# Per-engine step orders split into first turns, middle and end, with a rearranged prologue, in a fused decoder layer plus grouped attention

### What does this kernel compute?

```python
# layer 0: attentions with 16 heads of 16
ln = layernorm(x, ln1_s, ln1_b)
q, k, v = split(ln @ w_qkv + b_qkv)
x = x + merge(attention(q, k, v, ltor_mask)) @ w_ao + b_ao          # "S"
q = layernorm(x, ln2_s, ln2_b) @ w_q + b_q
k, v = split(ctx @ w_kv + b_kv)
x = x + merge(attention(q, k, v, cross_mask)) @ w_co + b_co         # "C"
x = x + gelu(layernorm(x, ln3_s, ln3_b) @ w1 + b1) @ w2 + b2        # "M", 1024 hidden
# attention: scores * mask - 10000 * (1 - mask), softmax
# layer 1: 32 query heads, 8 key heads of 8                          "G"
q, k, v = x @ Wq + bq, ctx @ Wk + bk, ctx @ Wv + bv
x = layernorm(gqa(q, k, v, additive mask) @ Wo + bo + x) * gamma + beta
```

### What was edited?

Each engine gets three lists: one for the first turns (in it, tiles 0 and 1), one repeated turns - 3 times, one for the end. A step's tile is now its count so far. On VectorE only the two S value buffers are zeroed ahead of the first step, the four others ahead of `RB`; `masked_keys("S")` comes behind the first step, and `BO` behind the first scores that follow `RB`. ScalarE issues seven loads fewer (SyncE has them) and runs one exponential on a constant before its steps. SyncE's order of loads is another. In TensorE's first list `ET1`, `V0G`, `V0C`, `V0S` and `V1C` come early and `KP0G` behind `PO0S00`; lists and parts of lists left out below differ from those of before by shifts of neighbouring steps.

```diff
@@ -50,50 +50,110 @@
-PE_ORDER = """
-OP1S' QP0G' V1G' SC0G0' LN01 KP1C' ET0 SC0G1' LN12' KP0S QP1C' QP0S SC1C0' PT0G00' PT0G01' ET1 KP0G PT0G10'
-SC0S0 V0C PO0G0' PT0G11' PT1C00' PO0G1' PT1C10' PO1C00' PO1C10' V0S CT0G' CT1C' KP0C PT0S10 OP1C' PT0S00 PO0S10
-PO0S00 OP0G' CT0S LN13' OP0S H10' H11' V1C H12' H13' LN02 Y10' QP0C Y11' SC0C0 Y12' Y13' V0G XT1' QP1G' PT0C10
-LN11 SC1G0' PT0C00 PO0C10 PO0C00 SC1G1' QP1S CT0C KP1S OP0C PT1G00' PT1G01' V1S PO1G0' SC1S0 LN03 KP1G PT1G10'
-H02 H01 H00 PT1G11' H03 PT1S10 PO1G1' PT1S00 CT1G' PO1S10 PO1S00 OP1G' Y00 Y01 Y02 Y03 CT1S XT0
-"""
...
-DVE_ORDER = """
-PO1S00' PO1S10' ST01 Y0' OP1S' ST12' SC0G01' SC0G00' MX0G01' SC0G11' SC0G10' MX0G00' MX0G10' SC1C00' SC1C10'
...
-SP_ORDER = """
-LC0 SR0' LE1 LX0 LX1 LE0 LC1 LG0 SR1' LG1
-"""
+PE_ORDERS = ("""
+LN01 ET1 ET0 KP0S QP0S SC0S0 V0G V0C V0S V1C PT0S10 PT0S00 PO0S10 PO0S00 KP0G CT0S LN11 OP0S KP0C QP1S LN02 QP0C
+SC0C0 KP1S V1S SC1S0 PT0C10 PT0C00 PO0C10 PO0C00 KP1G CT0C OP0C PT1S10 LN03 H01 H00 PT1S00 H03 H02 PO1S00 PO1S10
+Y00 Y01 Y02 Y03 CT1S XT0 OP1S QP0G V1G SC0G0 ET0 LN01 KP1C LN12 SC0G1 QP1C KP0S ET1 V0C SC1C0 PT0G00 PT0G01 QP0S
+PT0G10 KP0G PO0G0 PT0G11 SC0S0 PT1C00 PO0G1 PT1C10 PO1C00 PO1C10 V0S CT0G CT1C KP0C PT0S10 OP1C PT0S00 PO0S10
+PO0S00 OP0G CT0S LN13 OP0S H10 H11 V1C H12 LN02 H13 Y10 QP0C Y11 SC0C0 Y12 Y13 V0G XT1 QP1G PT0C10 LN11 SC1G0
+PT0C00 PO0C10 PO0C00 SC1G1 QP1S CT0C KP1S OP0C PT1G00 PT1G01 V1S PO1G0 SC1S0 LN03 PT1G10 KP1G H02 H01 H00 PT1G11
+H03 PT1S10 PO1G1 PT1S00 CT1G PO1S10 PO1S00 OP1G Y00 Y01 Y02 Y03 CT1S XT0
+""", """
...
+""", """
+OP1S QP0G V1G SC0G0 LN01 KP1C QP0S ET0 SC0G1 LN12 KP0S QP1C ET1 PT0G00 SC1C0 PT0G01 KP0G V0C PT0G10 PO0G0 SC0S0
+PT0G11 PT1C00 PO0G1 PT1C10 PO1C00 PO1C10 V0S CT0G CT1C KP0C PT0S10 OP1C PT0S00 PO0S10 PO0S00 OP0G CT0S LN13 OP0S
+H10 H11 V1C H12 LN02 H13 Y10 QP0C Y11 SC0C0 Y12 Y13 V0G XT1 QP1G PT0C10 LN11 SC1G0 PT0C00 PO0C10 PO0C00 SC1G1
+QP1S CT0C KP1S OP0C PT1G00 PT1G01 V1S PO1G0 SC1S0 LN03 KP1G PT1G10 H00 H01 H02 PT1G11 H03 PT1S10 PO1G1 PT1S00
+CT1G PO1S10 PO1S00 OP1G Y00 Y01 Y02 Y03 CT1S XT0 OP1S QP0G SC0G0 V1G KP1C SC0G1 LN12 QP1C PT0G00 SC1C0 PT0G01
+PT0G10 PO0G0 PT0G11 PT1C00 PO0G1 PT1C10 PO1C00 PO1C10 CT0G CT1C OP1C OP0G LN13 H10 H11 H12 H13 Y10 Y11 Y12 Y13
+XT1 QP1G SC1G0 SC1G1 PT1G01 PT1G00 PO1G0 PT1G10 PT1G11 PO1G1 CT1G OP1G
+""")
...
+ACT_ORDERS = ("""
+Z01 LN01 ET0 ET1 KP0S QP0S V0C V0S V0G V1C PT0S10 PT0S00 Z11 CT0S KP0G LN11 Z02 LN02 KP0C QP0C QP1S KP1S V1S
+PT0C10 PT0C00 CT0C KP1G Z03 LN03 PT1S10 H01 H00 PT1S00 GE00 H03 GE01 H02 GE02 GE03 Z01 CT1S XT0 QP0G Z12 V1G ET0
...
+DVE_ORDERS = ("""
+ST01 SC0S10 SC0S00 ST01 MX0S10 MX0S00 ST11 PO0S10 PO0S00 OP0S ST02 SC0C10 SC0C00 MX0C10 MX0C00 SC1S10 PO0C10
+PO0C00 MX1S10 OP0C ST03 SC1S00 MX1S00 H00 GE00 H01 H03 GE01 PO1S10 H02 GE02 GE03 PO1S00 Y0 OP1S ST12 SC0G01
...
+SP_ORDERS = ("""
+LE1 LE0 LX0 LC1 LE0 LG0 LC0 LX1 SR0 LX0 LC0 LG1 LE1 LX1 LG0 LG1 LC1 SR1
+""", """
+LC0 SR0 LE1 LX0 LX1 LE0 LC1 LG0 SR1 LG1
+""", """
+LX1 SR0 LE1 LC0 LG0 SR1 SR0 LE0 LC1 SR1 LG1 LX0
+""")
...
-def program(order, turns, **before):
...
+def program(orders, turns, **before):
+
+
+
+    first, middle, last = ([parse(word) for word in order.split()] for order in orders)
+    steps, count = [], {}
+    for step in first + middle * (turns - 3) + last:
+        steps.append((step, count.get(step, 0)))
+        count[step] = count.get(step, 0) + 1
+    assert set(count.values()) == {turns}
     for kind, once in before.items():
         at = [step[0] for step, tile in steps].index(kind)
         steps.insert(at, ((once, 0), 0))
@@ -141,14 +201,16 @@
 
 def build(nc, io, out):
     turns = io["x"].shape[0] * SEQ // (NSTREAM * TOK)
-    PE = program(PE_ORDER, turns, SC="RB", PT="BO")
-    DVE = program(DVE_ORDER, turns, SC="RB", MX="BO")
-    ACTS, POOL, SP = (program(order, turns) for order in (ACT_ORDER, POOL_ORDER, SP_ORDER))
+    PE = program(PE_ORDERS, turns, SC="RB", PT="BO")
+    DVE = program(DVE_ORDERS, turns, SC="RB")
+    masks = DVE.index((("RB", 0), 0)) + 1
+    DVE.insert(next(n for n in range(masks, len(DVE)) if DVE[n][0][0] != "SC"), (("BO", 0), 0))
+    ACTS, POOL, SP = (program(order, turns) for order in (ACT_ORDERS, POOL_ORDERS, SP_ORDERS))
     JOBS = [(step, tile, job, taker) for step, tile in PE for job, taker in jobs_of(step)]
     BANK = {entry[:3]: n % RING for n, entry in enumerate(JOBS)}
     SCORES = [(step, tile) for step, tile in PE if step[0] == "SC"]
-    FIRST = {"DVE SC": DVE.index(next(e for e in DVE if e[0][0] == "RB")),
-             "DVE MX": DVE.index(next(e for e in DVE if e[0][0] == "BO")),
+    FIRST = {"DVE RB": DVE.index(next(e for e in DVE if e[0][0] == "RB")),
+             "DVE BO": DVE.index(next(e for e in DVE if e[0][0] == "BO")),
              "POOL SC": POOL.index(next(e for e in POOL if e[0][0] == "SC"))}
 
     with ExitStack() as ctx:
@@ -195,6 +257,7 @@
         gamma = sb("gamma", D)
         beta = sb("beta", D)
         ident = sb("ident", P)
+        first_exp = sb("first_exp", 1)
         ones1 = sb("ones1", P)
         neghalf = sb("neghalf", SUB)
         onehot = {2: sb("onehot2", 4, 2), 4: sb("onehot4", 4, 4)}
@@ -327,31 +390,43 @@
             def weight(name, tile, dram):
                 sp.dma_start(tile, rows(dram)).then_inc(s_load[name], 16)
 
+            def column(name, tile, src):
+                sp.dma_start(tile[:], column_of(src), allow_slow_non_contiguous=True).then_inc(s_load[name], 16)
+
+            def spread(name, tile, src):
+                sp.dma_start(tile[:], row_of(src).broadcast_to([P, src.shape[0]])).then_inc(s_load[name], 16)
+
             load(xin, x_v, x_loaded, 0, 0)
             weight("w_qkv", w_qkv[:], io["w_qkv"])
             load(xin, x_v, x_loaded, 1, 0)
             for h in range(BPS):
                 sp.dma_start(mask_s[h * SEQ:(h + 1) * SEQ, :], io["mask_s"][0, 0]).then_inc(s_load["mask_s"], 16)
+            load(ein, e_v, e_loaded, 0, 0)
             weight("w_ao", w_ao[:], io["w_ao"])
-            load(ein, e_v, e_loaded, 0, 0)
+            load(ein, e_v, e_loaded, 1, 0)
             weight("w_co", w_co[:], io["w_co"])
+            weight("w_kv", w_kv[:], io["w_kv"])
             weight("g_o", g_o[:], io["Wo"])
             weight("g_q", g_qn, io["Wq"])
-            load(mask_c, mc_v, mc_loaded, 0, 0)
-            load(ein, e_v, e_loaded, 1, 0)
-            weight("w_kv", w_kv[:], io["w_kv"])
-            weight("w_q", w_q[:], io["w_q"])
-            load(mask_c, mc_v, mc_loaded, 1, 0)
+            for a, name in (("S", "b_ao"), ("C", "b_co"), ("G", "bo")):
+                spread(f"rows_{a}", row_o[a], io[name])
             for r in range(2):
                 weight("g_k", g_k[:, :, 64 * r:64 * r + 64], io["Wk"])
             weight("g_v", g_v[:], io["Wv"])
+            weight("w_q", w_q[:], io["w_q"])
+            load(mask_c, mc_v, mc_loaded, 0, 0)
+            load(mask_c, mc_v, mc_loaded, 1, 0)
+            column("cols_2", col_ln[2][0], io["ln2_s"])
+            column("cols_2", col_ln[2][1], io["ln2_b"])
+            column("cols_3", col_ln[3][0], io["ln3_s"])
+            column("cols_3", col_ln[3][1], io["ln3_b"])
+            weight("w_1", w_1[:], io["w_1"])
+            weight("w_2", w_2[:], io["w_2"])
+            spread("rows_M", row_o["M"], io["b2"])
             load(mask_g, mg_v, mg_loaded, 0, 0)
             load(mask_g, mg_v, mg_loaded, 1, 0)
-            weight("w_1", w_1[:], io["w_1"])
-            weight("w_2", w_2[:], io["w_2"])
-            for name, tile, src in (("rows_M", row_o["M"], io["b2"]), ("gamma_beta", gamma, io["gamma"]),
-                                    ("gamma_beta", beta, io["beta"])):
-                sp.dma_start(tile[:], row_of(src).broadcast_to([P, src.shape[0]])).then_inc(s_load[name], 16)
+            spread("gamma_beta", gamma, io["gamma"])
+            spread("gamma_beta", beta, io["beta"])
 
             for step, tile in SP:
                 kind, s = step[:2]
@@ -399,13 +474,9 @@
             column("cols_C", col_q["C"], io["b_q"])
             column("cols_C", col_k["C"], io["b_kv"][0:D])
             column("cols_M", col_1, io["b1"])
-            spread("rows_S", row_o["S"], io["b_ao"])
-            spread("rows_C", row_o["C"], io["b_co"])
-            spread("rows_G", row_o["G"], io["bo"])
-            column("cols_2", col_ln[2][0], io["ln2_s"])
-            column("cols_2", col_ln[2][1], io["ln2_b"])
-            column("cols_3", col_ln[3][0], io["ln3_s"])
-            column("cols_3", col_ln[3][1], io["ln3_b"])
+
+            act.wait_ge(s_const, 1)
+            nc.scalar.activation(first_exp[:], ones1[:, 0:1], ACT.Exp)
 
             seen = set()
 
@@ -464,7 +535,7 @@
                     a = step[2]
                     d, n = HD[a], VPAIRS[a]
                     if tile == 0:
-                        act.wait_ge(s_zeroed, 1 + 3 * s + "SCG".index(a))
+                        act.wait_ge(s_zeroed, 1 + 2 * "SCG".index(a) + s)
                     wait(act, filled, s, step, tile, "v")
```

(103 more changed lines are left out.)

### What does the profiler show before the change?

How to read it: one execution, slowest core, us unless ns; L and a number is a source line. 1 busy time by engine, 2 the same in 40 slices (tenths; PEclk the granted TensorE clock), 3 DMA queues, 4 the chain that set the end, 5 groups by cost and what they waited for, 6 DMA issues and landing times.

```text
span 1051.5 us, 28550 instructions
## 1 busy us (share of the span) xinstructions
PE 965.9 (92%) x12382; PEld 834.9 (79%) x12382; DVE 733.3 (70%) x1064; ACT 596.6 (57%) x1265; POOL 388.1 (37%) x447
## 2 busy tenths in 40 slices
PE   4567999999999999999999999999999999997874
PEld 3456798888988898888889898888889898886653
DVE  3525695887768695878768695879678795858262
ACT  2225567466567567566657566657658566653331
POOL 1123334245443434254433435153523445242201
PEclk9778999999999999999999999999999999998685
DMA  9000000011001000001001000101001000000000
GB/s 266 4 2 23 22 7 2 2 36 37 2 1 37 22 18 1 9 29 38 1 2 37 21 18 2 37 3 36 1 2 37 22 17 2 15 11 2 11 1 11
DMA packets 30710, 22.27 MB, mean 21 GB/s; under 512 B 14455, under 2 KB 29818, under 8 KB 30586
## 3 DMA queue, kind: packets, MB, share of 16 engines
q1 hardware_dynamic: 26384, 20.03, 6.3%
q10 hardware_dynamic: 4202, 0.41, 0.3%
HBM read 16.24 MB, written 4.19 MB: 19 GB/s over the span
## 4 chain that ended last, share of the span: by engine, by line
PE 87%; DVE 5%; ACT 4%; issue 2%; ACTq 1%; POOL 1%; POOLq 0%; DVEq 0%
PE ring L787 26%; PE ring L909 12%; PE ring L893 11%; PE ring L936 11%; PE ring L920 9%; PE ring L861 7%; PE ring L778 6%; PE scores L882 6%; DVE su L698 1%; DVE mx L697 1%; ACT su L478 1%; DVE su L688 1%; ACTq L384 1%; DVE xr L726 1%; ACT cT L424 1%
## 5 line engine op out<-in xcount | busy, mean ns | idle before, releaser
L478 ACT ACTIVATE su<-ring 128x512 f32<-128x512 f32 x256 | 137.9, 604 | 81.3 <-PE ring L893 79.9
L698 DVE TENSOR_TENSOR su<-su,mx 128x1024 f32<-128x1024 f32 x128 | 178.5, 1394 | 4.4
L697 DVE TENSOR_REDUCE mx<-su 128x16 f32<-128x1024 f32 x128 | 154.8, 1209 | 3.0 <-POOL su L580 2.7
L893 PE MATMUL ring<-ident,su 128*128 128x128 f32 x1024 | 139.2, 285 | 18.7 <-DVE su L698 18.3
L559 POOL TENSOR_SCALAR negm<-mv 128x2 f32<-128x2 f32 x64 | 14.7, 229 | 366.6 <-DVE mv L675 365.0
L893 PEld LDWEIGHTS ring<-ident,su 128*128 128x128 f32 x1024 | 120.8, 146 | 32.5 <-DVE su L698 21.5
L580 POOL TENSOR_TENSOR su<-su,off_c 128x1024 f32<-128x1024 f32 x32 | 82.9, 2612 | 151.5 <-DVE su L688 151.5
L787 PE MATMUL ring<-zT,w 128*128 128x256 f32 x512 | 118.6, 386 | 1.5 <-ACT zT L441 1.1
L936 PE MATMUL ring<-w,su 128*128 128x256 f32 x512 | 116.5, 381 | 0.2 <-DVE su L742 0.2
L580 POOL TENSOR_TENSOR su<-su,off_s 128x1024 f32<-128x1024 f32 x32 | 82.0, 2581 | 89.8 <-DVE su L688 89.8
L787 PEld LDWEIGHTS ring<-zT,w 128*128 128x128 f32 x512 | 97.0, 193 | 16.1 <-ACT zT L441 1.5
(11 more groups left out here) (155 smaller groups left out, 1824.6 us busy)
## 6 DMA issues: line engine op xcount, KB each, us to landing
xin<-in_x SPq DMA_DIRECT2D x16, 256.0 KB, 3.2
ein<-in_ctx SPq DMA_DIRECT2D x16, 256.0 KB, 3.3
out<-res SPq DMA_DIRECT2D x16, 256.0 KB, 3.3
w<-in_L_xattn_w SPq DMA_DIRECT2D x2, 1024.0 KB, 11.0
mask_c<-in_mask_Bx1xSxS_ff SPq DMA_DIRECT2D x16, 64.0 KB, 2.2
mask_g<-in_mask_Bx1xSxS_ff SPq DMA_DIRECT2D x16, 64.0 KB, 3.2
w_qkv<-in_L_xattn_w_qkv SPq DMA_DIRECT2D x1, 768.0 KB, 5.6
w_kv<-in_L_xattn_w_kv SPq DMA_DIRECT2D x1, 512.0 KB, 8.5
```

The costliest lines, as they stand in the source:

```text
L478: nc.scalar.activation(su[s][:, SLOT[step[2:]], n * 512:(n + 1) * 512], bank(step, tile, f"p{n}")[:], ACT.Exp).then_inc(by_act[s].sem, 1)
L697: link(dve.tensor_reduce(top, v, AX.X, ALU.max))
L698: dve.tensor_tensor(v, v, top.unsqueeze(2).to_broadcast([P, 16, SEQ]), ALU.subtract).then_inc(shifted[s].sem, 1)
L893: last = nc.tensor.transpose(b[:, c * P:(c + 1) * P], su[s][:, SLOT[step[2:]], lo:lo + P], ident[:])
```

### What were the times without the change?

| what | value |
|---|---|
| median time | 1055.15 us |
| profiled execution: time, span | 1053.29 us, 1051.5 us |
| busy share of PE, DVE, ACT, POOL | 92%, 70%, 57%, 37% |
| PE share of the chain that ended last | 87% |
| TensorE busy from 0 to 110 us | 67.9 us (sum of the 10 us windows) |
| TensorE busy from 940 us to the end | 79.7 us of 112 us (sum of the windows) |
| the two first xin loads, issue to landing | 5.0 us (median) |
| all loads of the prologue | 7.08 MB in the first 40 us |

### What was predicted before the run?

TensorE bounds the long middle (148.28 of 150 us busy); prologue 5, KP0G 5, stream 1's self steps 3 and drain 1 sum to minus 14 us, from 1055.15 to about 1041 us, eight times in ten 1032 to 1049.

### Did it help?

Change in run time: -1.6%.

| | before | after |
|---|---|---|
| median | 1053.99 us (4 runs, 1052.07 to 1055.5) | 1037.72 us (4 runs, 1034.77 to 1038.7) |
| ratio, 95% interval | | 0.9842 [0.9814, 0.987] |
| profiled execution: time, span | 1053.29 us, 1051.5 us | 1034.77 us, 1033.0 us |
| `Y` results on VectorE (the sum behind a tile's MLP, 16 in all): first, last | 120.8, 1007.4 us | 104.3, 991.0 us |

The change takes 16.3 us of the median, 1.6%. The profiled execution after is the fastest of its four, so its span overstates the gain by some 2 us.

The account below looks back on a forecast made before the run.

Parts of the forecast that it names:

- The middle gives nothing: Five middle turns, TensorE-bound: same steps in nearly the same order, so no change, within 2 us either way.
- The prologue gives 5 us: Start of the kernel: statistics, and so TensorE, can start some 5 us earlier; minus 5 us.
- Moving `KP0G` takes away most of TensorE's 6.68 us wait and gives 5 us: First turn: KP0G behind the first attention, value projections fill the wait for kbd0G's bank; minus 5 us.
- Self steps of stream 1 set earlier fill later gaps and give 3 us: First turn: stream 1's self steps, set earlier, fill later gaps; minus 3 us.
- The drain gives 1 us: End of the kernel: steps hardly reordered, the chain goes through all engines; minus 1 us.
- The way to the other side: First turn: ET1, V1C, KP1S, V1S delay stream 0's chain; middle loses 2 us; 1058 us; chance of slower 0.03.

### Why was the prediction right, and which of its terms was mis-sized?

The kernel was forecast at 1041 us, by 14 us less; it took 1037.72 against 1053.99 us, ratio 0.9842 [0.9814, 0.987]. The main cause is shown: the first turn is shorter, by a prologue that lets TensorE start 5.5 us earlier and by one step (`KP0G`, the G keys' projection of stream 0) that no longer blocks a PSUM bank. With these two parts alone the kernel took 0.9856 [0.9831, 0.9881] of the time before, 15 of the 16 to 17 us. Prologue and `KP0G` gave 15 us where 10 were forecast, and the rest about 1.5 where 4 were. These errors partly cancel, so it is in part luck that the total came within 4 us.

- "The middle gives nothing": right. A turn takes 116.9 us in both, and with the middle and end lists put back the ratio was 0.984.
- "The prologue gives 5 us": right in its mechanism. The small loads' issues on ScalarE end at 6.7 us instead of 12.3 and VectorE reads x at 4.68 us instead of 10.29; the first matmul comes at 9.36 instead of 14.89 us. The two halves were not run apart, but by the profiles both were needed: before, ScalarE was free for its first activation at 13.65 us, and the layernorm values that this reads were ready at 12.93; with the change it is 8.14 and 7.33 us. So with ScalarE's half alone that activation would have come at 12.93 us at best, and with VectorE's alone at 13.65 (estimates from these four times). As time the prologue gave 4.6 us alone (ratio 0.9956) and, taken away from the whole change, cost 8.7 us (0.9925 against 0.9842). The clock has a part in the difference: the first context matmuls take 2.07 us at 2.4 GHz in the profile of the change and 3.63 us at 1.2 GHz in that of the old prologue. How large its part is in the medians is not shown.
- "Moving `KP0G` takes away most of TensorE's 6.68 us wait and gives 5 us": this is the term that was mis-sized. Moved alone in the kernel before, it brought the first transposes from 48.57 to 38.37 us and 8.3 us of time (ratio 0.9921); on top of the new prologue it brought about 10 us (0.9856 against 0.9956). The forecast took VectorE's preparation as what would still hold them. It does (VectorE then runs from it to the output bias rows with 0.33 us between), but the forecast overlooked that before VectorE stood idle for 9.36 us behind its preparation: the `BO` matmuls that it waited for were queued on TensorE behind the same 6.68 us wait and the projections after it, and moved up with them, 33.54 instead of 43.74 us for the first bias row.
- It also overlooked what the new order adds there: GpSimd's mask offset behind `XB0S` (x plus the output bias), and so behind `BO`, and VectorE's statistics of a second x tile (`ST01`), behind a load. Prologue and `KP0G` alone have the transposes at 33.16 us, the whole change at 37.91. With those two steps moved behind the scores and the maxima they came at 34.77 us. So the 5 us at the transposes, beside the prologue's 5.5, were a larger gain partly given back, not the sum as told.
- "Self steps of stream 1 set earlier fill later gaps and give 3 us": not confirmed. All new orders beyond prologue and `KP0G` together are worth about 1.5 us (0.9856 against 0.9842, intervals overlapping). From transposes to first `Y` the changed kernel needs 66.4 us against 72.2 before, but 70.9 in the profile of the kernel with the middle and end lists put back, whose instructions are the same up to there, so most of that difference is clock.
- "The drain gives 1 us": the profile has 2 us (42.0 against 44.1 us from the last `Y` to the end), but the old end list costs nothing in time (0.984), and from the fourteenth `Y` to the end, kernels with one and the same end list differ by 4 to 6 us; no part of the gain can be put down to the list.
- What was missing is TensorE's clock as a term of the sum. In 42 to 50 us its granted clock is 0.98 with the change and 0.56 in the kernel whose instructions were the same until then, and the first `Y` comes at 104.31 and 108.59 us.
- The way to the other side (stream 1's steps and `ET1` pushing stream 0's chain back by as much as was won) did not come about: TensorE waits 0.45 us for the ein load ahead of the early transposes, and the early value projections put the first `BO` matmul at 27.39 us, only 1.7 us behind the 25.70 that prologue and `KP0G` alone have.

### What carries over to other kernels?

In a software pipeline whose middle is bound by one engine, only the first turn and the drain are left to order, and a lead won before the pipeline is full is kept: here 16.5 us at the first `Y`, 16.4 at the fourteenth, 16.3 in the median. In the first turn look for the in-order step that holds a shared bank for an operand that isn't ready; moving one such step alone was worth 8.3 us, half of this change. Afterwards look again at what each engine's queue has ahead of the same point, since a step that is harmless in steady state (`XB0S`) can hold it in the first turn.

### What did the runs show of the hardware?

**The clock falls differently in executions of the same order.** TensorE was busy 3.92 of 12 us in 30 to 42 us in both the changed kernel and the one with the old middle and end lists. Its clock over 42 to 50 us was then 0.98 in the first and 0.56 in the second, with the same instructions up to there, and the first `Y` differed by 4.3 us. The Trainium skill, "TensorE: Matmul & The Clock Gate", section "Part 1: The HAM clock gate (the "warmup" mystery)", says that the gate knows two levels, 1.2 and 2.4 GHz, and that its sampling does not restart with the kernel, so that the same kernel meets it in another phase from run to run. The trace agrees on the levels: the same 64 matmuls take 3.63 us in the one kernel and 2.07 in the other, at about half and full clock. That the phase is the cause here is not shown. A change of a microsecond or two in such a start can't be judged from one execution.

**GpSimd holds up tiny VectorE instructions.** Before, VectorE prepares the cross keys while GpSimd adds the mask offset:

```profile
28.22 4.65 POOL L580 TENSOR_TENSOR su<-su,off_s 128x1024 f32<-128x1024 f32 x2 [14.96 <-DVE su L688]
29.11 1.49 DVE L594 TENSOR_SCALAR bias_q_C<-bias_q_C 128x2 f32<-128x2 f32 x1
30.63 2.25 DVE L595 TENSOR_TENSOR bias_k_masked_C<-bias_k_C,headmask 128x4 f32<-128x4 f32 x1
```

With the change GpSimd stands still then, and the same two take:

```profile
23.06 0.16 DVE L665 TENSOR_SCALAR bias_q_C<-bias_q_C 128x2 f32<-128x2 f32 x1
23.25 0.16 DVE L666 TENSOR_TENSOR bias_k_masked_C<-bias_k_C,headmask 128x4 f32<-128x4 f32 x1
```

1.49 and 2.25 us against 0.16 each, and the second ends with GpSimd's adds, at 32.88 against 32.87 us. With `XB0S` and the second `ST01` moved back in the changed kernel, the adds run early again (21.17 us) and so does the delay:

```profile
22.07 1.50 DVE L661 TENSOR_SCALAR bias_q_C<-bias_q_C 128x2 f32<-128x2 f32 x1
23.59 2.29 DVE L662 TENSOR_TENSOR bias_k_masked_C<-bias_k_C,headmask 128x4 f32<-128x4 f32 x1
```

The Trainium skill, "SBUF — State Buffer", section "SBUF: two separate sides", calls the port pair that the two engines share an exclusive lock, which goes for a whole instruction to whichever starts first: a GpSimd instruction, or a VectorE one in a 2-port mode or, where GpSimd's reads SBUF, with two inputs in SBUF. The trace agrees for the second instruction, which has two such inputs; in which mode the first one ran no run here shows. Statistics with one input are not held: at 34.00 us, beside the late adds of the changed kernel, they take 0.75 us as without them. So the late mask offset, which costs the transposes time, saves VectorE some 3.4 us just before.
